# Reordering the first chunks of an attention and feed-forward block: loads, transpositions, key additions, and two scalings moved between engines

### Which function is being tuned?

```python
def _layernorm(x, axis=-1, eps=1e-05): ...

def attn(x, wq, wk, wv, wo):            # H, HKV, DH = 16, 4, 128
    q, k, v = ...                       # x @ w.T, split in heads
    q = _rope(q); k = _rope(k)
    k = jnp.repeat(k, GROUPS, axis=1);  v = jnp.repeat(v, GROUPS, axis=1)
    def step(kv, inp):                  # over chunks of tokens
        qi, ki, vi = inp
        scores = jnp.einsum('bhid,bhjd->bhij', qi, ki) * diag[None]
        o_intra = jnp.einsum('bhij,bhje->bhie', scores, vi)
        o_inter = jnp.einsum('bhid,bhde->bhie', qi * q_dec[None, :, :, None], kv)
        kv = blk[None, :, None, None] * kv + jnp.einsum('bhjd,bhje->bhde', ki * k_dec[None, :, :, None], vi)
        return (kv, o_intra + o_inter)
    ...
    return jnp.einsum('bse,de->bsd', o, wo)

def ffn(x1, ...):
    w_up = dequant4bit(w_up_q, w_up_scale).T        # (q - 7.5) * scale
    x2 = relu(x1 @ w_up + b_up + x1 @ w_up_lora_a @ w_up_lora_b)
    w_down = dequant4bit(w_down_q, w_down_scale).T
    return x2 @ w_down + b_down + x2 @ w_down_lora_a @ w_down_lora_b

x = x + attn(_layernorm(x), wq, wk, wv, wo)
x = x + ffn(_layernorm(x), ...)
```

### What does the change do?

It does these things:

- chunk 1 of x is loaded behind all four key pieces, not ahead of the last; the row of products on a constant tile has 6 and not 8 calls before the first transposition;
- TensorE's list for chunks 0 to 3 is written out: half of chunk 0's values stand ahead of the transposition of chunk 1 and half behind it, the other transpositions and the sums are moved, and chunk 1's keys go to a bank of their own;
- the lists of VectorE, ScalarE and GpSimd for these chunks are written out to match; VectorE makes the low part of piece 7 as well; the scale of chunks 4 and 5 is still made by GpSimd, but ahead of its loop;
- in chunks 3 to 12 GpSimd's addition of the rotated keys waits until VectorE has made the first low part of the previous chunk's decayed values, and VectorE always rotates the keys first;
- ScalarE's root adds the epsilon itself, so it waits for the statistics alone;
- two more feed-forward pieces (six instead of four) are centered by ScalarE and scaled by GpSimd.

```diff
-POOL_TILES = 4
+POOL_TILES = 6
-WARM_UPS = (8, 4)
+WARM_UPS = (6, 4)
...
-    LOW_ON_DVE = (0, 1, 4, 5)
+    LOW_ON_DVE = (0, 1, 4, 5, 7)
...
+    def key_bank(n):
+
+        assert starts_at[0] >= 3
+        return bank_st[0] if n == 1 else bank_k
...
         for p in range(KT):
-            if p == KT - 1:
-                load_x(1)
             load_piece(p)
+        load_x(1)
...
-                for i in range(POOL_TILES):
+                for i in range(STAGES):
                     load_piece(FFN_FIRST + i)
...
         def keys(n):
             pe.wait_ge(tr_lo_ready, TR_USE["x", n] + 1)
-            if n >= 1:
-                pe.wait_ge(k_rotated, n)
-            project_by_token(bank_k, n, 0).then_inc(kproj_ready, 1)
+            if n >= 2:
+                pe.wait_ge(k_rotated, n if n > 2 else 1)
+            project_by_token(key_bank(n), n, 0).then_inc(kproj_ready, 1)
...
-        for n in range(CHUNKS):
+        keys(0)
+        project_by_token(bank_v, 0, KT, range(KT // 2))
+        transpose_x(1)
+        project_by_token(bank_v, 0, KT, range(KT // 2, KT)).then_inc(vproj_ready, 1)
+        keys(1)
+        values(1)
+        transpose_x(2)
+        state_sums(0, (0,))
+        keys(2)
+        state_sums(0, (1,))
+        transpose_x(3)
+        values(2)
+        state_sums(1)
+        for n in range(3, CHUNKS):
             keys(n)
-            if n != 1 and n + 1 < CHUNKS:
+            if n + 1 < CHUNKS:
                 transpose_x(n + 1)
             values(n)
-            if n == 1:
-                transpose_x(2)
...
             dve.wait_ge(std_ready, on_dve(i))
+            dve.wait_ge(var_ready, on_dve(i))
...
         high_weight(1)
+        low_weight(1)
         low_of_transposed(("x", 0))
-        low_weight(1)
         statistics(1)
         norm_scale(1)
         low_weight(4)
         low_weight(5)
-        for n in range(CHUNKS):
...
+        rotate_keys(0)
+        low_weight(7)
+        low_of_transposed(("x", 1))
+        statistics(2)
+        norm_scale(2)
+        low_keys(0)
+        low_decayed(0, 0)
+        low_of_transposed(("x", 2))
+        rotate_keys(1)
+        low_decayed(0, 1)
+        statistics(3)
+        rotate_keys(2)
+        low_decayed(1, 0)
+        low_keys(1)
+        low_of_transposed(("x", 3))
+        low_decayed(1, 1)
+        low_keys(2)
+        statistics(4)
+        for n in range(3, PRE_CHUNKS + 1):
+            rotate_keys(n)
+            for u in range(2):
+                low_decayed(n - 1, u)
+            low_of_transposed(("x", n + 1))
...
-            act.wait_ge(var_ready, on_dve(i))
-            act.activation(ln_std[:, cols], ln_ve[:, cols], ACT.Sqrt).then_inc(std_ready, 1)
+            act.wait_ge(ln_chain, ln_chain_before(("statistics", i)) + 2 * len(LN_GROUPS[i]))
+            act.activation(ln_std[:, cols], ln_mv[:, cols, 1], ACT.Sqrt, bias=ln_eps[:, 0:1]).then_inc(std_ready, 1)
...
         normalize(0)
+        high_weight(2)
         high_of_transposed(("x", 0))
-        high_weight(2)
         high_weight(3)
         root(1)
         high_weight(4)
+        high_weight(5)
         normalize(1)
-        for p in range(5, 2 * KT):
-            high_weight(p)
+        high_weight(6)
+        high_weight(7)
         high_of_transposed(("x", 1))
...
         prepare(2)
+        center_stage(4)
         prepare(3)
+        center_stage(5)
...
+        add_keys(0)
+        for u in range(2):
+            decay_values(0, u)
+        decay_values(1, 0)
+        add_keys(1)
+        decay_values(1, 1)
+        norm_scale(3)
+        for n in range(2, CHUNKS):
+            if 2 < n <= PRE_CHUNKS:
+
+                pool.wait_ge(vd_lo_ready, 2 * (n - 1) + 1)
             add_keys(n)
...
         for i in range(FFN_AHEAD - 1):
+            if i == STAGES:
+                scale_weight(4)
+                scale_weight(5)
             low_weight(FFN_FIRST + i)
```

More of the change, by code:

```diff
@@ L591, in _ @@
                 sp.wait_ge(q_rotated, H)
-                for i in range(POOL_TILES):
+                for i in range(STAGES):
                     load_piece(FFN_FIRST + i)
             if t == 13:
-                for i in range(POOL_TILES, FFN_AHEAD):
+                for i in range(STAGES, FFN_AHEAD):
                     load_piece(FFN_FIRST + i)
@@ L629, in transpose_k, with project_by_token @@
             mm.then_inc(tr_ready, 1)
-        def project_by_token(out, n, first):
+        def project_by_token(out, n, first, kts=range(KT)):
             hi, lo = xt(n)
             c0 = live_col(n)
-            for kt in range(KT):
+            for kt in kts:
                 if n == 0:
@@ L843, in _ @@
                 state_sums(n - 1, (1,))
-            elif n >= 1:
+            else:
                 state_sums(n - 1)
@@ L971, in table @@
                 return ap.to_broadcast([P, *lead, HALF])
-            src, dst, other = halves(bank_k[:, :]), halves(k_tok[n % 2][2]), halves(rot_b(n))
+            src, dst, other = halves(key_bank(n)[:, :]), halves(k_tok[n % 2][2]), halves(rot_b(n))
             dve.tensor_tensor(dst, src, table(cos_tok, heads, 2), ALU.mult)
@@ L1100, in _ @@
         low_weight(5)
-        for n in range(CHUNKS):
[L1102 to L1123, removed]
+        rotate_keys(0)
[21 more added lines that the diff above has]
+            low_of_transposed(("x", n + 1))
+            if n == PRE_CHUNKS:
                 low_of_transposed(("k", n))
-            if n < CHUNKS - 1:
-                low_keys(n)
+            low_keys(n)
             if n == 3:
@@ L1129, in _ @@
                 dve.tensor_tensor(late_lo, late_full, late_hi.bitcast(F32), ALU.subtract).then_inc(late_lo_ready, 1)
-            if n >= 2 and n + 4 < CHUNKS:
+            if n + 4 < CHUNKS:
                 if n % 2 == 0:
@@ L1135, in _ @@
                     norm_scale(ln_group_of(n + 3))
+        for n in range(PRE_CHUNKS + 1, CHUNKS):
+            decay_sums(n - PRE_CHUNKS - 1, 0)
+            low_decayed(n - 1, 0)
+            rotate_keys(n)
+            decay_sums(n - PRE_CHUNKS - 1, 1)
+            low_decayed(n - 1, 1)
+            if n + 1 < CHUNKS:
+                low_of_transposed(("x", n + 1))
+            else:
+                low_last_values()
+            low_of_transposed(("k", n))
+            if n < CHUNKS - 1:
+                low_keys(n)
         dve.wait_ge(xn_ready, CHUNKS)
@@ L1334, in hidden @@
                .then_inc(h_ready, 1)
-        act.wait_ge(warm, 2)
+        act.wait_ge(warm, 4)
         act.activation(warm_up[:, 1:2], warm_up[:, 0:1], ACT.Sqrt)
@@ L1347, in _ @@
         high_weight(4)
+        high_weight(5)
         normalize(1)
-        for p in range(5, 2 * KT):
-            high_weight(p)
+        high_weight(6)
+        high_weight(7)
         high_of_transposed(("x", 1))
-        for n in range(CHUNKS):
+        copy_values(0)
+        high_keys(0)
+        root(2)
+        high_decayed(0, 0)
+        normalize(2)
+        high_of_transposed(("x", 2))
+        copy_values(1)
+        high_decayed(0, 1)
+        normalize(3)
+        high_of_transposed(("x", 3))
+        high_decayed(1, 0)
+        high_keys(1)
+        high_decayed(1, 1)
+        copy_values(2)
+        high_keys(2)
+        normalize(4)
+        for n in range(3, CHUNKS):
             if n > PRE_CHUNKS:
                 copy_sums(n - PRE_CHUNKS - 1, 0)
-            if n >= 1:
-                high_decayed(n - 1, 0)
+            high_decayed(n - 1, 0)
             if n > PRE_CHUNKS:
                 copy_sums(n - PRE_CHUNKS - 1, 1)
[L1359 to L1363, removed]
+            high_decayed(n - 1, 1)
+            if n % 2 == 1 and n + 3 < CHUNKS and ln_group_of(n + 3) not in LN_ON_POOL:
                 root(ln_group_of(n + 3))
-            if 1 <= n < CHUNKS - 1:
+            if n < CHUNKS - 1:
                 high_of_transposed(("x", n + 1))
             copy_values(n)
-            if n == 1:
-                normalize(3)
             if n == 3:
@@ L1374, in _ @@
                 high_keys(n)
-            if n == 0:
-                root(2)
             if n >= PRE_CHUNKS:
                 high_of_transposed(("k", n))
-            if 2 <= n < CHUNKS - 2:
+            if n < CHUNKS - 2:
                 normalize(n + 2)
@@ L1518, in residual @@
             pool.tensor_tensor(x_own[:, c, :], x_own[:, c, :], b_down, ALU.add).then_inc(res_ready, 1)
+        pool.wait_ge(warm, 6)
         pool.wait_ge(ln_ready, 1)
@@ L1535, in _ @@
             if n % 2 == 1 and n + 3 < CHUNKS and ln_group_of(n + 3) in LN_ON_POOL:
-                if n == 1:
-                    pool.wait_ge(warm, 6)
                 norm_scale(ln_group_of(n + 3))
```

### What does the profiler show before the change?

The page is one execution under the profiler, slowest core; times in us unless marked ns, Lnnn a source line. Parts: engine busy times, 40 slices in busy tenths (PEclk is TensorE's granted clock), DMA queues, the critical chain, the costliest instruction groups (busy, mean ns, idle before and its releaser), DMA issues.

```text
span 366.4 us, 5177 instructions; the slowest of 8 cores (365.7 to 366.4 us)
## 1 busy us (share of the span) xinstructions
PE 354.4 (97%) x1748; PEld 297.9 (81%) x1748; DVE 277.1 (76%) x451; ACT 184.8 (50%) x318; POOL 253.6 (69%) x205
## 2 busy tenths in 40 slices
PE   8799899999999999999999999999999999999996
PEld 6588789777788887778888888888898888888884
DVE  3898778898989993987675556636999987889812
ACT  3455556455547766876645554454545333232310
POOL 0568678888878883975742765664248999999950
PEclk9999999999999999999999999999999999999999
DMA  7994000001000340662152424499627999878503
GB/s 182 283 318 159 0 4 0 2 0 57 3 0 0 61 141 0 157 189 60 28 144 88 114 57 88 133 194 197 109 52 138 198 251 203 183 168 180 66 0 114
DMA packets 23641, 39.60 MB, mean 108 GB/s; under 512 B 3136, under 2 KB 5952, under 8 KB 23616
## 3 DMA queue, kind: packets, MB, share of 16 engines
q1 hardware_dynamic: 23616, 39.28, 45.3%
HBM read 38.22 MB, written 1.05 MB: 107 GB/s over the span
## 4 chain that ended last, share of the span: by engine, by line
PE 76%; DVE 13%; POOL 4%; issue 4%; ACT 3%; DVEq 0%; POOLq 0%
PE bank_st L194 13%; PE bank_st L196 12%; PE bank_st L195 12%; DVE arena_r L989 4%; PE bank_tr L715 4%; PE bank_k L194 3%; PE bank_k L196 3%; PE bank_k L195 3%; PE bank_tr L194 3%; PE bank_tr L195 3%; PE bank_tr L196 3%; PE bank_v L194 3%; PE bank_v L196 3%; PE bank_v L195 3%; POOL arena L1480 2%
## 5 line engine op out<-in xcount | busy, mean ns | idle before, releaser
L1443 POOL TENSOR_TENSOR w_ring_r<-w_ring,w_ring_r 128x512 fp32r<-128x512 f32 (+1 forms) x68 | 92.3, 1372 | 42.9 <-ACT w_ring_r L1231 42.5
L1480 POOL TENSOR_TENSOR arena<-arena,k_decay 128x512 f32<-128x512 f32 (+3 forms) x52 | 54.4, 1073 | 14.0 <-PE bank_st L196 13.4
L1231 ACT CAST w_ring_r<-w_ring 128x512 fp32r<-128x512 f32 (+1 forms) x71 | 41.9, 609 | 37.5 <-DVE w_ring L1071 37.4
L989 DVE TENSOR_TENSOR arena_r<-arena,arena_r 128x1024 fp32r<-128x1024 f32 (+6 forms) x30 | 39.4, 1344 | 0.6 <-ACT arena_r L1266 0.5
L1067 DVE SCALAR_TENSOR_TENSOR w_ring<-arena,w_ring 128x512 f32<-128x512 int32 x28 | 38.6, 1378 | 0.0
L1266 ACT CAST arena_r<-arena 128x1024 fp32r<-128x1024 f32 (+6 forms) x30 | 25.5, 870 | 24.8 <-POOL arena L1480 24.8
L194 PE MATMUL bank_st<-xt_own_r,w_ring_r 128*128 128x512 f32 (+1 forms) x96 | 34.3, 358 | 0.0
L195 PE MATMUL bank_st<-xt_own_r,w_ring_r 128*128 128x512 f32 (+1 forms) x96 | 34.0, 354 | 0.0
L196 PE MATMUL bank_st<-xt_own_r,w_ring_r 128*128 128x512 f32 (+1 forms) x96 | 34.0, 354 | 0.0
L1462 POOL TENSOR_TENSOR arena<-arena,rot 128x384 f32<-128x384 f32 (+1 forms) x16 | 24.9, 1553 | 8.1 <-DVE rot L976 8.0
L1494 POOL TENSOR_TENSOR rot<-rot,arena 128x512 f32<-128x512 f32 x16 | 20.7, 1294 | 12.7 <-ACT rot L1283 12.6
(11 more groups left out here) (172 smaller groups left out, 1011.5 us busy)
## 6 DMA issues: line engine op xcount, KB each, us to landing
w_ring<-in_w_attn SPq DMA_DIRECT2D x32, 256.0 KB, 4.2
arena<-in_w_ffn SPq DMA_DIRECT2D x32, 256.0 KB, 5.2
w_ring<-in_w_scale SPq DMA_DIRECT2D x64, 128.0 KB, 5.6
arena<-in_x SPq DMA_DIRECT2D x5, 512.0 KB, 9.1
states<-in_lora SPq DMA_DIRECT2D x10, 256.0 KB, 4.1
w_ring<-in_w_attn SPq DMA_DIRECT2D x8, 192.0 KB, 6.1
x_own<-in_x SPq DMA_DIRECT2D x2, 512.0 KB, 10.1
arena<-in_c_q_decay SPq DMA_DIRECT2D x4, 256.0 KB, 4.9
```

What stands on the lines that cost most here:

```text
L989: dve.tensor_tensor(lo, full, hi.bitcast(F32), ALU.subtract).then_inc(vd_lo_ready, 1)
L1231: act.copy(w_hi(p)[:, cols], w_full(p)[:, cols]).then_inc(w_hi_ready, 1)
L1443: pool.tensor_tensor(lo, full, hi.bitcast(F32), ALU.subtract).then_inc(w_lo_pool, 1)
L1480: ins = pool.tensor_tensor(dst[:, heads, :], v, dec, ALU.mult)
```

### How long did it take before?

| | before |
|---|---|
| median of 3 runs | 369.88 us (369.4 to 370.16) |
| the profiled execution | 368.23 us, span of the slowest core 366.4 us |
| spans of the 8 cores | 365.7 to 366.4 us, granted clock 0.998 to 1.0 |
| TensorE busy | 354.4 us (97%) |
| VectorE busy | 277.1 us (76%) |
| GpSimd busy | 253.6 us (69%) |
| ScalarE busy | 184.8 us (50%) |
| chain that ended last | PE 76%, DVE 13%, POOL 4%, issue 4%, ACT 3% |

### What was predicted before the run?

TensorE was taken to bound the kernel nearly everywhere, with room only at the start. The terms 0.9 + 2.0 - 0.4 + 0.5 = 3.0 us took 369.88 us to 366.9 us, range 365.4 to 369.4.

### What happened to the run time?

About level: a run takes 0.35% less time than it did.

| | before | changed |
|---|---|---|
| first timing, 18 executions of each | 369.91 us | 368.61 us |
| ratio | | 0.9965 (0.995 to 0.998) |
| the profiled execution | 368.23 us | 367.93 us |
| its span, slowest core | 366.4 us | 366.1 us |
| VectorE busy | 277.1 us | 269.0 us |

The change gained 1.3 us of 369.9, where 3.0 had been forecast; 368.61 us lies inside the stated range of 365.4 to 369.4, but the gain is less than half of the one forecast. One execution of the changed kernel that took 373 us, and single executions of several kernels on two other chips that took 403 to 412 us, with the four cores of a die at mean clocks of 0.82 to 0.93, are left out of the ratios.

A forecast was written before the change was run, and what follows sets the result against it.

The forecast's parts named there:

- 2.5 at the start of the kernel: Start of the kernel: 0.9 us from chunk 0 sooner, plus 2.0 us of idle TensorE, minus 0.4 us lost again.
- Holding the additions wins or loses a few tenths, count 0.: Steady chunks, TensorE idle 1.23 us in 42: holding GpSimd's key additions may win or lose a few tenths, counted 0.
- the strongest way to a loss: Ten chunks: held key additions make GpSimd 0.4 us late in each, ending at 370.9 us; chance of slower 0.10.
- Two constant products less bring chunk 0 forward by 0.9 us.: Start: twelve warm-up instructions instead of 16 end near 7.2 us, so chunk 0's transposition comes about 0.9 us sooner.
- 2.0 of the 2.35 idle us come back, 0.4 is lost again.: TensorE from 9.96 to 18.15 us: reordering regains 2.0 of 2.35 idle us; 0.4 us lost behind the next chunks.
- Two scalings off VectorE bring 0.5 us at the feed-forward entry.: Feed-forward entry, 275 to 290 us, TensorE idle 0.82 us: two scalings moved from VectorE to GpSimd gain 0.5 us.

### Why the gain was less than half of the forecast

**The main cause.** The whole measured gain comes from the hold, the wait of GpSimd's key additions in chunks 3 to 12 for VectorE's first low part. It had been counted as 0. Next to nothing comes from the rest, which had been counted as 3.0 us: 2.5 at the start of the kernel and 0.5 at the feed-forward entry. The kernel before with the hold alone took 367.11 us where it took 368.27 without (ratio 0.9969, 0.9957 to 0.9981); the changed kernel without the hold took 368.77 us (ratio 1.0006, 0.999 to 1.0021); the whole change has 0.9965 (0.995 to 0.998) where it was first timed, and 0.9974 (0.9959 to 0.9989) on another chip. That the kernel got faster at all, and that 368.61 us lies inside the stated range, was luck: the gain came from a term that the sum did not have.

**"Holding the additions wins or loses a few tenths, count 0."** Wrong: it wins 1.1 us. The addition runs on GpSimd while VectorE subtracts on the same memory, and both subtractions of a chunk's decayed values then take 2.37 us instead of 1.56. VectorE's 30 instructions of this kind fell from 39.4 to 32.0 us in all. TensorE needs these low parts for the sums of every chunk, and its idle time from 30 to 125 us fell from 2.8 to 2.2 us in the mean of the cores: a wait of 0.9 us near 37 us has gone on each of them. TensorE's busy time fell too, from 354.0 to 353.2 us; what in its products got shorter is open. With the hold alone the lead over the kernel before is won in two places, 0.6 us from chunk 4's keys to chunk 5's and 1.2 us from chunk 9's to chunk 12's (0.3 are lost again by chunk 15), and not in every chunk. About a seventh of the 7.4 us reaches the end; the rest was off TensorE's path. The Trainium skill says in "GPSIMD Engine Reference", section "Key points", that GpSimd shares its interfaces to SBUF with VectorE and contends with VectorE's instructions that have two inputs in SBUF. The trace agrees, with 2.37 against 1.56 us. The forecast also named the hold as the strongest way to a loss, by a GpSimd that falls behind; GpSimd did start its addition 1.3 us later, behind the subtraction, and TensorE waits for one of these additions, for 0.3 us in all.

**"Two constant products less bring chunk 0 forward by 0.9 us."** The size came out, the reason didn't. In the mean of the cores TensorE ends chunk 0's key products at 11.8 us and not at 12.7, 0.9 us sooner, but with the eight calls put back it ends them at 11.95 and their rotation starts 0.1 us later than with six. The constant products ahead of the first transposition ended sooner than sized (at 5.8 to 7.0 us, not "near 7.2"), but chunk 0 is normalized only at 6.7 to 7.5 us, so TensorE got a gap of up to 1.5 us there instead. The 0.9 us come from the rest of the new front: the key products take 2.4 us and not 3.1, where 0.4 us had been a wait for the low part of a key piece. By the traces before and after it is the order of the casts and subtractions of the key pieces, which no run took by itself. VectorE starts the rotation of these keys 1.9 us sooner.

**"2.0 of the 2.35 idle us come back, 0.4 is lost again."** The 2.0 us is the term that was sized worst. TensorE's idle time in stretches of the kernel (from and to in us), as the mean of the eight cores, in us, before and in the second trace of the changed kernel, taken on another chip:

| | 5:10 | 10:15 | 15:20 | 20:25 | 25:30 | 30:38 |
|---|---|---|---|---|---|---|
| before | 0.05 | 1.86 | 0.49 | 0.32 | 0.02 | 0.92 |
| changed | 1.03 | 1.42 | 0.16 | 0.28 | 1.18 | 0.09 |

From 10 to 20 us 0.8 us came back and not 2.0, and from 5 to 10 us 1.0 us of new idle time stands where constant products ran before. From 25 to 30 us 1.2 us are lost, while the 0.8 us between 30 and 38 us have gone, so the net loss behind the next chunks is 0.3 us, near the 0.4 forecast. From 5 to 38 us TensorE is idle for 4.2 us, where it was 3.7: of the idle time nothing came back on balance, and the little that the start is ahead at 38 us it owes to constant products that don't run any more. The wait from 25 to 30 us is made by the order of the new lists: the cast of chunk 1's decayed values, ready at 25.3 us, stands on ScalarE behind the cast of transposed chunk 3, for which ScalarE waits 2.62 us. With these two exchanged, TensorE's wait of 1.3 us fell to 0.5 on every core, and a new one of 0.35 us came on seven of the eight. Of the 1.9 us by which chunk 0's keys are rotated sooner than before, 0.25 to 0.5 are left at chunk 3.

**The slowest core.** The forecast added durations of one core. In the median core the front does gain: 365.26 us without the hold against 365.95 before, 0.7 us. But the time is that of the slowest of eight. Before, every core waited the same 1.4 to 1.5 us for a chain of computation on chunk 1, and the loads of the value pieces had that time to land. Now the values are wanted first, and each core waits for its own loads, 0.4 us on one and 2.1 us on another. The median and the slowest core were 0.5 us apart before and are 1.0 us apart now (1.2 us in the first timing). In kernels with the new front 17 of 52 executions had a core more than 1.2 us behind the median core, without it none of 48 (43 before, 5 with the hold alone). Four of the late cores were traced, and each had waited 1.9 to 2.1 us for chunk 0's values. The clock adds to it: in 11 of the 17 the slowest core has a mean clock of 0.995 or less, and in both of these that were traced it fell to 0.5 for 3.4 us, after gaps of 1.1 and 2.06 us and of 1.4 and 1.9 us; half speed for 3.4 us is worth 1.7 us, by an estimate from these numbers. Of all the 52, 15 had a core with such a clock. Against that, so had 3 of the 48, so the front isn't the only way to get there. Neither the two constant products nor the place of chunk 1's load accounts for it by itself: 3 of 11 executions had a late core with eight products, 1 of 5 with the load put back (with which the wait ahead of chunk 0's values was 0.3 to 0.6 us on seven cores, and 2.1 us still on one). What would make the cores even again is open; loading the value pieces in another order wasn't tried.

**"Two scalings off VectorE bring 0.5 us at the feed-forward entry."** They bring nothing: with four pieces on GpSimd again the kernel is 1.82 us ahead of the one before as it enters this stage and 1.80 us at the end. VectorE's work was taken from the wrong side of a wait. First core 0 of the changed kernel in its second trace, then core 0 of the kernel before (start us, us, engine, line):

```profile
270.82 0.68 DVE L1087 TENSOR_TENSOR w_ring<-bank_v,w_ring 128x512 f32<-128x512 f32 x1
273.46 0.43 DVE L1098 CAST kt_own_r<-kt_own 128x512 fp32r<-128x512 f32 x1 [1.96 <-ACT kt_own L1361]
273.80 0.68 DVE L1083 SCALAR_TENSOR_TENSOR w_ring<-arena,w_ring 128x512 f32<-128x512 int32 x1
275.85 1.78 DVE L1083 SCALAR_TENSOR_TENSOR w_ring<-arena,w_ring 128x512 f32<-128x512 int32 x1
```

```profile
269.27 0.68 DVE L1067 SCALAR_TENSOR_TENSOR w_ring<-arena,w_ring 128x512 f32<-128x512 int32 x1
272.14 1.29 POOL L1443 TENSOR_TENSOR w_ring_r<-w_ring,w_ring_r 128x512 fp32r<-128x512 f32 x1 [4.61 <-ACT w_ring_r L1231]
272.18 1.79 DVE L1067 SCALAR_TENSOR_TENSOR w_ring<-arena,w_ring 128x512 f32<-128x512 int32 x1
274.00 0.69 DVE L1071 TENSOR_TENSOR w_ring<-bank_v,w_ring 128x512 f32<-128x512 f32 x1
274.83 0.43 DVE L1082 CAST kt_own_r<-kt_own 128x512 fp32r<-128x512 f32 x1
275.18 0.68 DVE L1067 SCALAR_TENSOR_TENSOR w_ring<-arena,w_ring 128x512 f32<-128x512 int32 x1
277.22 1.77 DVE L1067 SCALAR_TENSOR_TENSOR w_ring<-arena,w_ring 128x512 f32<-128x512 int32 x1
```

The scaling of 1.79 us that went to GpSimd stood where VectorE has to wait for the first hidden tile anyway: before, VectorE was done 0.14 us ahead of that tile's cast, now it waits 1.96 us for it. From 271.50 to 273.80 us it has none of this work, and the pieces behind, with their own 1.78 us, stand where they stood, earlier only by the lead of 1.4 us. TensorE's wait of 0.8 us for the sum of such a later piece is in both traces.

**The clock.** The first trace of the changed kernel has 15.2 us at 0.8125 of the full clock, which took back 1.1 us of its lead in the mean (1.81 us at chunk 15, 0.70 at task 4). It would be easy to put the missing gain down to it. But the trace of the same kernel on another chip has no such stretch, and the kernel gained no more there against the one before, since that was faster on that chip as well, by 1.7 us. The Trainium skill tells of a limiter that takes the whole die to 13/16 when several of its cores run dense products, in "TensorE: Matmul & The Clock Gate", Part 1. Here 0.8125, which is 13/16, stands in the trace from one chip, for 15 to 18 us of each core, and in none of the traces from two others with the same eight cores at work.

### What carries over to other kernels?

Where one engine subtracts or adds on two operands in SBUF and another does so beside it, look whether the one on the critical path is stretched, and hold the other back for that instruction. A front that waits for computation is the same on all cores, and one that waits for loads is not: count its gain on the slowest core, not on the mean one. Before work is moved from a busy engine, look for the wait that follows it; only work behind the last such wait counts.

### What did the runs show of the hardware?

- VectorE's subtraction with both inputs in SBUF is stretched by a GpSimd addition at the same time: 2.37 us for the pair instead of 1.56. The scaling of a weight piece shows the same: 0.68 us with GpSimd idle (at 269.27 us), 1.79 us where GpSimd's subtraction had started 0.04 us ahead of it (at 272.14 us, 1.29 us long). A scaling that started 0.16 us ahead of GpSimd's next subtraction (at 275.18 us) took 0.68 us.
- The granted clock of one core fell to 0.5 for 3.4 us, 1.3 us after a gap of 2.06 us had ended, with a gap of 1.1 us some 5 us ahead of it. One product took 0.52 us instead of 0.34. Another core fell in the same way after gaps of 1.4 and 1.9 us. Cores with 0.6 and 2.1 us at these places, with 1.2 and 1.7 us, and one with 2.5 us at the second alone, did not fall.
- All eight cores of one chip ran at 0.8125 for 15 to 18 us in all, most of it from 150 to 165 us. The traces of this kernel and its variants from two other chips have a clock of 1.0 there.
